# Perceiver layer on eight cores: three casts and one split of the expert weights move inside the MLP stage

## The chip, the cores and the metric

The kernel runs as one program on the 8 cores of one Trainium2 chip. Each core works on its own 128 tokens (two sequences of 64) and reads all weights from HBM itself; the cores exchange nothing. The metric is the device time of the slowest core, in microseconds (us), so a change counts only where it changes the core that ends last.

## The reference, cut to what matters

Three blocks follow one another, each added to the residual `x`: cross attention over a context of 512 keys, a cosine attention with a gelu MLP, and a routed feed-forward with 32 experts. The last two parts are those that matter here:

```python
# MLP of the second block: 512 -> 2048 -> 512
mlp = jnp.dot(jax.nn.gelu(jnp.dot(y, W1) + b1), W2) + b2
# third block: one expert of 32 per token, 512 -> 128 -> 512
logits = x_flat @ router_w.T + router_b
routed_idx = jnp.argmax(logits, axis=-1)
h = jax.nn.relu(x_flat @ w1 + b1)          # for every expert
out = jax.nn.relu(h @ w2 + b2)             # the routed one is kept
```

The kernel computes all 32 experts for all tokens and keeps the routed one. It does so with split operands: a float32 value is written as a rounded high part plus a low part (value minus high part), and a product is made of three matmuls (low times high, high times low, high times high). So every weight that takes part in such a product needs one cast (the high part) and one subtraction (the low part) after it has landed.

## The kernel before, in words

Each engine has a program of its own, written out by hand in issue order; semaphores join them. An engine waits at the first instruction whose semaphore is not there yet, and everything behind it on that engine waits too.

**The MLP stage.** The 2048 hidden columns come in four groups (`gq` 0 to 3). TensorE runs up 0, up 1, down 0, up 2, down 1, up 3, down 2, down 3 (`mlp_up`, line 1016 for its matmuls, and `mlp_down`, whose three matmuls are lines 788 to 790). Between the up and the down product of a group stand four gelus on ScalarE (line 436), a cast of the 512 hidden columns on ScalarE (line 439, semaphore `hid_hi`) and the matching subtraction on VectorE (line 685 calls the helper of line 462, semaphore `hid_lo`). Down 3 is done in two column halves; VectorE adds each half to the residual (lines 692 and 696), takes the layer norm's statistics, and writes the centred tokens (line 702), which TensorE transposes (line 798). The router's product (line 1044), the choice of expert on VectorE (lines 714 to 724) and the expert stage (line 1059 and lines 788 to 790) follow.

**The expert pieces.** The experts' weights come as 16 pieces of 1 MB, each 128x2048, piece 0 to piece 15. SyncE issues their loads in order (line 159). ScalarE casts every piece (`expert_high`, line 431). The low part is VectorE's for pieces 0, 2, 4, 6, 10 and 14 (`expert_low`, line 670, helper line 462) and GpSimd's for the others (helper line 223, in blocks of 512 columns for pieces 1 and 3, of 1024 later). Pieces 0 to 5 are cast already during the MLP stage, behind the gelu groups; pieces 2 to 5 also wait for a down product to free their room (`dn_mm`; piece 5 for the last one). GpSimd splits pieces 1 and 3 in the MLP stage, raises the variance to its power (line 227) and then waits for the routing (`route_ok`, set by line 724) before it goes on with piece 5 and the rest.

**Loads behind the splits.** The load of piece 7 waits for the low part of piece 0, that of piece 8 for piece 1, that of piece 9 for piece 2, and so on, in SyncE's order.

Of the kernel before, what the change touches and what calls it, by code (L numbers as in the profile page):

```python
# [40 lines left out]
def build(nc, x, ctxT, Wq, Wk, Wv, Wo, WQK, WV, WO, W1, W2, E1, E2, e2, columns, rows, consts, out):  # L41
    from contextlib import ExitStack
    with ExitStack() as ctx:
# [256 lines left out]
        def _(act):  # L300
# [121 lines left out]
            def expert_high(j):  # L422
                act.wait_ge(S[f"ex_in{j % EX_SLOTS}"], 16 * (j // EX_SLOTS + 1))
                if j < 2:
                    act.wait_ge(S["wo2_mm"], 2)
                elif j < 6:
                    act.wait_ge(S["dn_mm"], j - 1 + (j == 5))
                else:
                    kind, i = PIECES[j - 6]
                    act.wait_ge(S[("eup_mm", "edn_mm")[kind]], i + 1)  # L430
                a.copy(ex[j][:, 0], ex_raw[j]).then_inc(S["ex_hi"], 1)  # L431

            for gq in range(MLP_G):
                act.wait_ge(S["up_mm"], gq + 1)
                for c in range(4):
                    ins = a.activation(hF[:, gq, c * P:(c + 1) * P], UP[gq][:, c * P:(c + 1) * P], ACT.Gelu_apprx_tanh, bias=b1[:, 4 * gq + c:4 * gq + c + 1])
                ins.then_inc(S["gelu_ok"], 1)
                act.wait_ge(S["gelu_ok"], gq + 1)
                a.copy(hid[gq][:, 0], hF[:, gq].rearrange("p (c n) -> p c n", c=4)).then_inc(S["hid_hi"], 1)  # L439
                for j in ((), (0, 1), (2, 3), (4, 5))[gq]:  # L440
                    expert_high(j)
            act.wait_ge(S["t_mm"], 5)
            a.copy(fT[:, 0:2], bank[0][:, HALF[0]].rearrange("p (k n) -> p k n", k=2)).then_inc(S["fT_act"], 1)
# [14 lines left out]
        def _(dve):  # L458
            d = nc.vector

            def low(dst, src, hi):
                return d.tensor_tensor(dst, src, hi.bitcast(F32), ALU.subtract)  # L462
# [205 lines left out]
            def expert_low(j):  # L668
                dve.wait_ge(S["ex_hi"], j + 1)
                low(ex[j][:, 1], ex_raw[j], ex[j][:, 0]).then_inc(S["ex_lo_dve"], 1)  # L670
# [12 lines left out]
            for gq in range(MLP_G):  # L683
                dve.wait_ge(S["hid_hi"], gq + 1)
                low(hid[gq][:, 1], hF[:, gq].rearrange("p (c n) -> p c n", c=4), hid[gq][:, 0]).then_inc(S["hid_lo"], 1)
                if gq in (1, 2):
                    expert_low(2 * gq - 2)


            dve.wait_ge(S["dn_mm"], MLP_G)  # L690
# [478 lines left out]
```

## Time and profile before

| what | us |
|---|---|
| median of 3 runs | 189.42 (187.87 to 189.47) |
| profiled execution, device time | 190.29 |
| its span, slowest core (core 2) | 188.4 |
| spans of cores 0 to 7 | 180.8, 184.9, 188.4, 180.7, 182.9, 183.2, 182.6, 187.8 |
| TensorE busy on core 2 | 170.0 (90%) |
| GpSimd busy | 123.3 (65%) |
| VectorE busy | 110.9 (59%) |
| ScalarE busy | 89.9 (48%) |

The span runs from the first to the last instruction of a core; what the device time has beyond it lies around the program. The busy shares are averages over stages with different limits, and the profile page describes core 2 alone; the other cores are read with the same views. Times in the rows count from the start of each core's span. PEclk is the granted share of TensorE's full clock: 1.00 is 2.4 GHz and 0.50 is 1.2 GHz.

### The profile page before, as it was taken

To read this page: it belongs to the slowest core of one execution; us is meant where nothing else is said; L and a number is where in the kernel's file an instruction comes from. 1 tells how busy PE (TensorE), PEld (TensorE's weight loads), DVE (VectorE), ACT (ScalarE), POOL (GpSimd) and SP (SyncE) were. 2 spreads that over 40 slices of the span, in tenths; PEclk is the share of its full clock that TensorE was granted. 3 is DMA by queue.
4 is the path that set the end of the run, shared out by engine and by line. 5 is a ranking of instruction groups with operands and counts; after the bars stand their busy time and mean duration, and the time that the engine had idled before them with its cause. 6 is when DMAs were issued, how large, how long until landed. Compare 5 with 4: busy or idle time off the path is not lost.

```text
span 188.4 us, 3160 instructions; the slowest of 8 cores (180.7 to 188.4 us)
## 1 busy us (share of the span) xinstructions
PE 170.0 (90%) x1256; PEld 138.9 (74%) x1256; DVE 110.9 (59%) x228; ACT 89.9 (48%) x138; POOL 123.3 (65%) x90
## 2 busy tenths in 40 slices
PE   7898999899989998979979999649899999999793
PEld 7567667677748886759969899449668788878472
DVE  0555564425674447999830464524797279939931
ACT  4326171534753497912387359562355566740000
POOL 0000990993248991048089999990199999999960
PEclk9999999999999999999978999966999999999999
DMA  5899999202424067099950999999956996000001
GB/s 148 227 328 308 306 334 353 108 3 43 186 45 181 0 188 261 12 275 299 317 237 0 292 306 296 327 353 358 317 217 212 323 339 230 0 0 0 3 0 56
DMA packets 7118, 36.68 MB, mean 195 GB/s; under 512 B 800, under 2 KB 1312, under 8 KB 3264
## 3 DMA queue, kind: packets, MB, share of 16 engines
q1 hardware_dynamic: 7104, 36.49, 59.6%
q8 instruction: 10, 0.16, 0.4%
q14 instruction: 4, 0.03, 0.1%
HBM read 36.22 MB, written 0.26 MB: 194 GB/s over the span
## 4 chain that ended last, share of the span: by engine, by line
PE 50%; DMA 18%; DVE 14%; POOL 7%; ACT 6%; issue 2%; SPq 1%; DVEq 0%; POOLq 0%
PE psum L1059 12%; DMA plain_arena<-E 8%; PE psum L788 8%; PE psum L790 7%; PE psum L789 7%; DMA plain_arena<-W 6%; DVE split_arena L462 5%; PE psum L1016 5%; DMA plain_arena<-Wk 4%; POOL split_arena L223 4%; DVE split_arena L754 2%; PE psum L855 2%; PE psum L867 2%; PE psum L923 2%; POOL split_arena L220 2%
## 5 line engine op out<-in xcount | busy, mean ns | idle before, releaser
L223 POOL TENSOR_TENSOR split_arena<-plain_arena,split_arena 128x512 fp32r<-128x512 f32 (+1 forms) x53 | 96.2, 1850 | 16.9 <-DVE plain_arena L627 11.5
L462 DVE TENSOR_TENSOR split_arena<-plain_arena,split_arena 128x512 fp32r<-128x512 f32 (+2 forms) x29 | 40.6, 1411 | 27.5 <-ACT split_arena L439 15.6
L788 PE MATMUL psum<-split_arena 128*128 128x512 f32 (+1 forms) x120 | 46.7, 389 | 6.8 <-DVE split_arena L462 4.5
L789 PE MATMUL psum<-split_arena 128*128 128x512 f32 (+1 forms) x120 | 44.5, 371 | 0.0
L790 PE MATMUL psum<-split_arena 128*128 128x512 f32 (+1 forms) x120 | 44.4, 370 | 0.0
L431 ACT CAST split_arena<-plain_arena 128x2048 fp32r<-128x2048 f32 x16 | 30.6, 1910 | 22.9 <-PE psum L1059 10.3
L788 PEld LDWEIGHTS psum<-split_arena 128*128 128x128 f32 x120 | 23.7, 197 | 15.5 <-DVE split_arena L462 5.0
L790 PEld LDWEIGHTS psum<-split_arena 128*128 128x128 f32 x120 | 23.7, 198 | 3.6
L789 PEld LDWEIGHTS psum<-split_arena 128*128 128x128 f32 x120 | 23.8, 198 | 2.9
L1059 PE MATMUL psum<-split_arena 128*128 128x512 f32 x96 | 23.2, 394 | 0.0
L1059 PEld LDWEIGHTS psum<-split_arena 128*128 128x128 f32 x96 | 17.7, 188 | 4.3 <-issue 0.8
L233 POOL TENSOR_SCALAR plain_arena<-plain_arena,exp_recips 128x512 f32<-128x512 f32 x16 | 10.8, 698 | 14.2 <-DVE exp_recips L512 14.2
L227 POOL TENSOR_TENSOR rstd<-rstd,minus_half 128x1 f32<-128x1 f32 x5 | 2.8, 559 | 21.8 <-DVE rstd L478 21.8
L1016 PE MATMUL psum<-plain_arena 128*128 128x128 f32 x128 | 16.5, 294 | 0.6 <-ACT plain_arena L385 0.6
L1016 PEld LDWEIGHTS psum<-plain_arena 128*128 128x128 f32 x128 | 16.3, 209 | 1.0 <-issue 0.8
L330 ACT ACTIVATE plain_arena<-psum,minus_max 128x512 f32<-128x512 f32 x16 | 10.8, 686 | 8.6 <-DVE minus_max L517 8.6
L754 DVE SCALAR_TENSOR_TENSOR split_arena<-psum,constant_columns,split_arena 128x256 fp32r<-128x256 f32 x32 | 13.0, 473 | 0.1
L809 PE MATMUL psum<-ones 128*128 128x128 f32 x76 | 10.9, 306 | 1.0 <-POOL ones L251 1.0
L517 DVE TENSOR_REDUCE minus_max<-psum 128x1 f32<-128x512 f32 x16 | 10.0, 682 | 2.5 <-PE psum L855 2.5
L809 PEld LDWEIGHTS psum<-ones 128*128 128x128 f32 x76 | 10.6, 223 | 1.0 <-POOL ones L251 1.0
L220 POOL TENSOR_SCALAR split_arena<-plain_arena 128x512 fp32r<-128x512 f32 (+2 forms) x7 | 7.5, 1069 | 4.9 <-DMA plain_arena<-ctxT 4.3
L390 ACT CAST split_arena<-plain_arena 128x2048 fp32r<-128x2048 f32 x4 | 7.6, 1896 | 5.4 <-DMA plain_arena<-W 5.4
(118 smaller groups left out, 189.5 us busy)
## 6 DMA issues: line engine op xcount, KB each, us to landing
plain_arena<-E SPq DMA_DIRECT2D x16, 1024.0 KB, 10.1
plain_arena<-W SPq DMA_DIRECT2D x8, 1024.0 KB, 7.6
plain_arena<-WO SPq DMA_DIRECT2D x2, 1024.0 KB, 11.2
plain_arena<-WV SPq DMA_DIRECT2D x2, 1024.0 KB, 12.5
plain_arena<-ctxT SPq DMA_DIRECT2D x6, 256.0 KB, 8.5
plain_arena<-Wq SPq DMA_DIRECT2D x1, 1024.0 KB, 9.9
plain_arena<-Wo SPq DMA_DIRECT2D x1, 1024.0 KB, 13.9
plain_arena<-Wk SPq DMA_DIRECT2D x3, 256.0 KB, 5.9
```

What stands on the lines that cost most here:

```text
L220: return g.tensor_scalar(dst, src, 1.0, 1.0, ALU.mult, ALU.mult)
L223: return g.tensor_tensor(dst, src, hi.bitcast(F32), ALU.subtract)
L233: g.tensor_scalar(probs[:, hp], probs[:, hp], rs[:, hp:hp + 1], 1.0, ALU.mult, ALU.mult).then_inc(S["norm_ok"], 1)
L431: a.copy(ex[j][:, 0], ex_raw[j]).then_inc(S["ex_hi"], 1)
L462: return d.tensor_tensor(dst, src, hi.bitcast(F32), ALU.subtract)
L754: ins = d.scalar_tensor_tensor(out=hid[i % 4][:, :, e], in0=idx.unsqueeze(1).to_broadcast([P, 2, P]), scalar=enum[:, 4 * i + e:4 * i + e + 1],
L788: mm(dst, w[1], m[0], start=first, stop=False)
L789: mm(dst, w[0], m[1], start=False, stop=False)
L790: return mm(dst, w[0], m[0], start=False, stop=last)
L809: mm(bank[b][:, 0:P], ones[:], ones[:], start=True, stop=True)
L1016: ins = mm(UP[gq][:, c * P:(c + 1) * P], w1_raw[gq][:, k, c * P:(c + 1) * P], fT[:, k], start=i == 0, stop=i == KD - 1)
L1059: ins = mm(UP[i % 4], xT[:, sx, k], ex[j][:, se, k], start=se == 1 and k == 0, stop=sx == 1 and k == KD - 1)
```

## The change

ScalarE's casts of pieces 0 to 5 keep their order, but their places between the gelu groups change: none, one, two and three behind groups 0, 1, 2 and 3, where it was none, two, two and two. On VectorE the split of piece 2 moves from behind the hidden split of group 2 to behind that of group 3, the last one; the split of piece 0 keeps its place behind that of group 1.

```diff
@@ -437,7 +437,7 @@
                 a.copy(hid[gq][:, 0], hF[:, gq].rearrange("p (c n) -> p c n", c=4)).then_inc(S["hid_hi"], 1)
-                for j in ((), (0, 1), (2, 3), (4, 5))[gq]:
+                for j in ((), (0,), (1, 2), (3, 4, 5))[gq]:
                     expert_high(j)
@@ -683,8 +683,8 @@
                 low(hid[gq][:, 1], hF[:, gq].rearrange("p (c n) -> p c n", c=4), hid[gq][:, 0]).then_inc(S["hid_lo"], 1)
-                if gq in (1, 2):
-                    expert_low(2 * gq - 2)
+                if gq in (1, 3):
+                    expert_low(gq - 1)
```

## Rows read from the trace of the kernel before

**Rows 1.** Spans and mean granted TensorE clock of three of the eight cores.

```profile
core 0: 180.8 us, clock 0.997
core 2: 188.4 us, clock 0.973
core 7: 187.8 us, clock 0.973
```

**Rows 2.** Chain of waits, core 2, MLP stage: start, length, what.

```profile
105.67 14.41 DMA plain_arena<-E
120.11 1.90 ACT split_arena L431
122.01 1.05 ACT plain_arena L436 x4
...
123.73 1.40 DVE split_arena L462
...
130.70 0.44 DVE plain_arena L696
```

**Rows 3.** ScalarE's timeline, core 2: start, length, instruction, idle before and releaser.

```profile
112.05 1.92 ACT L431 CAST split_arena<-plain_arena 128x2048 fp32r<-128x2048 f32 x1 [1.91 <-DMA plain_arena<-E]
...
115.55 1.89 ACT L431 CAST split_arena<-plain_arena 128x2048 fp32r<-128x2048 f32 x1
```

**Rows 4.** TensorE's timeline, core 2: up 2, up 3, first matmul of down 3.

```profile
107.87 3.73 PE L1016 MATMUL psum<-plain_arena 128*128 128x128 f32 x32
...
114.17 3.73 PE L1016 MATMUL psum<-plain_arena 128*128 128x128 f32 x32
...
125.17 0.58 PE L788 MATMUL psum<-split_arena 128*128 128x256 f32 x1 [4.53 <-DVE split_arena L462]
```

**Rows 5.** One stretch, core 2: busy PE, PEld, DVE, ACT, POOL; PEclk, DMA share, GB/s.

```profile
124.00:128.00 4.00, 2.83 (x13) 2.83 (x14) 1.12 (x1) 1.50 (x1) 3.48 (x3) 0.50 1.03 344
```

**Rows 6.** Line 159, core 2: issues of pieces 4 and 5, time to landing.

```profile
L159 SPq DMA_DIRECT2D plain_arena<-E x2: 328/482/637, 111.6 to 112.0; - x2
DMA to landing us min/median/max: 10.8/11.9/13.0
```

**Rows 7.** VectorE's timeline, core 2: split of piece 2, route.

```profile
117.48 3.10 DVE L462 TENSOR_TENSOR split_arena<-plain_arena,split_arena 128x2048 fp32r<-128x2048 f32 x1 [0.19 <-ACT split_arena L431]
...
135.94 0.30 DVE L724 TENSOR_SCALAR route<-constant_columns,expert_no,rstd 128x32 f32<-128x32 f32 x1
```

**Rows 8.** GpSimd's timeline, core 2: split of piece 3, and of the pieces after the route.

```profile
122.08 5.39 POOL L223 TENSOR_TENSOR split_arena<-plain_arena,split_arena 128x512 fp32r<-128x512 f32 x4 [0.38 <-ACT split_arena L431]
...
136.32 45.90 POOL L223 TENSOR_TENSOR split_arena<-plain_arena,split_arena 128x1024 fp32r<-128x1024 f32 x16 [3.63 <-DVE route L724]
```

**Rows 9.** VectorE's timeline, core 0, MLP stage to the route.

```profile
112.31 3.38 DVE L462 TENSOR_TENSOR split_arena<-plain_arena,split_arena 128x2048 fp32r<-128x2048 f32 x1 [1.13 <-ACT split_arena L431]
117.38 1.25 DVE L462 TENSOR_TENSOR split_arena<-plain_arena,split_arena 128x512 fp32r<-128x512 f32 x1 [1.69 <-ACT split_arena L439]
120.41 0.69 DVE L692 TENSOR_TENSOR plain_arena<-psum,plain_arena 128x512 f32<-128x512 f32 x1 [1.78 <-PE psum L790]
...
121.85 0.43 DVE L696 TENSOR_TENSOR plain_arena<-psum,plain_arena 128x256 f32<-128x256 f32 x1 [0.28 <-PE psum L790]
...
128.32 0.30 DVE L724 TENSOR_SCALAR route<-constant_columns,expert_no,rstd 128x32 f32<-128x32 f32 x1
128.53 2.28 DVE L462 TENSOR_TENSOR split_arena<-plain_arena,split_arena 128x2048 fp32r<-128x2048 f32 x1
```

**Rows 10.** Core 7: VectorE's split of piece 14, TensorE behind it, GpSimd beside it.

```profile
167.11 7.60 DVE L462 TENSOR_TENSOR split_arena<-plain_arena,split_arena 128x2048 fp32r<-128x2048 f32 x1
...
126.93 4.58 PE L1059 MATMUL psum<-split_arena 128*128 128x512 f32 x12
...
176.34 0.79 PE L788 MATMUL psum<-split_arena 128*128 128x512 f32 x1 [4.83 <-DVE split_arena L754]
...
158.39 14.17 POOL L223 TENSOR_TENSOR split_arena<-plain_arena,split_arena 128x1024 fp32r<-128x1024 f32 x6
```

## The prediction, made before the changed kernel ran

> **What bounds the kernel now.** I read the spans of all cores first. The slowest is core 2; core 7 stands 0.6 us behind it, and core 0 ends 7.6 us earlier than core 2 [rows 1]. Eight cores run one program, so the question is what the two late ones have that core 0 lacks, and it is a different thing in each.
>
> Core 2's chain of waits shows its part. In the MLP stage it runs over the landing of piece 3, ScalarE's cast of it, the last gelu group, the hidden cast and VectorE's split [rows 2], and then down 3. The reader is to see that the gelus at 122.01 do not wait for TensorE: up 3 was done at 114.17 + 3.73 = 117.90 [rows 4]. They wait because piece 3's cast stands ahead of them on ScalarE, and piece 3 lands at 105.67 + 14.41 = 120.08. So TensorE idles 4.53 us before down 3 [rows 4], and behind that its granted clock is 0.50 [rows 5], the 1.2 GHz level: from the first matmul of down 3 to the second residual add it takes 130.70 - 125.17 = 5.53 us.
>
> Core 0 has its pieces earlier. Its hidden split of group 3 starts at 117.38, the second residual add at 121.85 [rows 9]. With 1.25 us for that split, down 3 there takes 121.85 - 118.63 = 3.22 us.
>
> From the choice of expert on, both cores look the same: 188.4 - 135.94 = 52.5 us on core 2 [rows 1, 7] and 180.8 - 128.32 = 52.5 us on core 0 [rows 1, 9]. GpSimd fills that stage with 16 instructions in 45.90 us, begun right behind the route [rows 8]. What moves the route moves the end by as much.
>
> Core 7's lateness lies behind its route. Its MLP stage looked like core 0's in the same view, but the split of piece 14 on VectorE took 7.60 us beside GpSimd's six instructions, and TensorE idled 4.83 us for it [rows 10]. The same split costs 2.28 us at the best moment [rows 9].
>
> **The change on core 2, step by step.** Nothing is added or removed: three casts and one split stand elsewhere.
>
> Gelu group 2 loses piece 1's cast ahead of it. Up 2 ends at 107.87 + 3.73 = 111.60 [rows 4], and ScalarE is idle until 112.05 [rows 3], so the group starts then at the latest. Gelus and hidden cast take 123.73 - 122.01 = 1.72 us [rows 2], to 113.8 at most; the casts of pieces 1 and 2 follow (1.92 and 1.89 us; both have landed, since the latter ran at 115.55 without idle time [rows 3]), to 117.6. Up 3 is then the last condition of gelu group 3, at 117.9, not 122.0.
>
> From the gelus to the first matmul of down 3 it took 125.17 - 122.01 = 3.16 us, so down 3 starts at 121.1, 4.1 us earlier. TensorE's stall shrinks to about half a microsecond. Core 0, whose mean clock is 0.997 [rows 1], does down 3 at full clock, so I take its 3.22 us: 5.53 - 3.22 = 2.3 us less. The second add could be at 124.3, 6.4 us earlier.
>
> The moved split gives part of it back. VectorE did piece 2 in 3.10 us at 117.48 [rows 7], where nobody waited for it. Now it starts at 121.1, ahead of the first residual add, which is ready at half of down 3, 122.7. Its price lies between 2.28 and 3.38 us [rows 9]. The low end applies while GpSimd is idle, and on core 2 GpSimd waits for piece 3's cast until 122.08 [rows 8]; I take 2.28, so VectorE is free at 123.4. The first add and its sums keep the second add back by 121.85 - 120.41 = 1.44 us or less [rows 9], so that one stands at 124.8 (125.9 with 3.38).
>
> Behind it core 2 has 135.94 - 130.70 = 5.24 us to the route [rows 2, 7], core 0 128.32 - 121.85 = 6.47 us [rows 9]. The difference is GpSimd: on core 2 it was idle from 127.5, having finished piece 3 (122.08 + 5.39 [rows 8]); on core 0 it was still splitting. After the change GpSimd's work stays where it is, because piece 3's landing sets it, and core 2's norm falls beside it. I take 6.47: route at 131.3, 4.6 us earlier. The bounds are 4.6 + 1.2 = 5.8 with the quiet norm, and 4.6 - 1.1 = 3.5 with the dear split.
>
> Casts of pieces 3, 4 and 5 now stand in a row ahead of the token copy that the router needs. Piece 3: 120.1 to 122.0. Pieces 4 and 5 land at 111.6 + 10.8 = 122.4 and 112.0 + 13.0 = 125.0 [rows 6]. Piece 5's cast runs to 126.9; the copy is due behind the transposes, at 124.8 + 1.3 for sums and mean + some 1.5, about 127.6. That is cover of 0.7 us; if piece 5 lands later than that, it is what is late next. SyncE's load of piece 9 waits for piece 2's split, 3 us later than now, but its queue still holds four loads whose landings take 10 to 14 us, and ScalarE casts piece 9 only in the expert stage: nothing.
>
> **The sum.** Core 2: 188.4 - 4.6 = 183.8. Around its span the profiled execution has 190.29 - 188.4 = 1.9 us: 185.7. That execution stands 0.9 us above the median of the runs, 189.42; a median execution would give 184.8 if the saving is the same. I forecast 185.5.
>
> **The cores with early pieces lose a little.** On core 0 only the split of piece 2 matters: it falls from behind group 2, where it cost nothing (112.31 to 115.69 [rows 9]), between the hidden split and the first add. The hidden split ends at 118.63 or up to half a microsecond earlier (piece 3's cast stood ahead of its gelus too); plus 3.38 that is 121.5 to 122.0, against 120.41 for the first add. The second add is late by about as much less what it had to spare: some 1 us, span 181.8. That core does not decide.
>
> **A rule weighed.** Rows 10 show that a VectorE split can be passed by: GpSimd's instructions there last 14.17/6 = 2.36 us each, and 7.60 us is 2.28 of work and 5.3 of waiting, more than two of them. The Trainium skill (SBUF — State Buffer, section "SBUF: two separate sides") says that whichever of the two engines starts first holds the shared port pair for its whole instruction and the other blocks. Read as a wait for one instruction, this would make the split at most 2.36 + 2.28 = 4.6 us, and core 7 would end about 3 us earlier; the trace agrees with the blocking, not with one instruction as its limit.
>
> **Rivals.** *The collision stays (0.29).* Core 7's loss is none of the MLP stage's. If in most executions some early core has it, its span becomes 187.8 plus most of the 1 us of the late add: 188.5, device time 190.4, or 0.5% above the median shown. For it: core 7 alone holds the time at 189.7 already, near two of the three runs. Against it: one core in eight has it, and it needs an arrival late in a GpSimd instruction; before it, core 7's first 12 expert matmuls took 4.58 us, at half clock, which shifted VectorE against GpSimd.
>
> *The late add brings the collision to a late core (0.17).* This ends slower. Now TensorE goes idle sooner before the norm (down 3 begins earlier, the norm later, by 1.5 us on core 0). A lower clock at the first expert matmuls becomes more likely on every core, core 2 included, which so far came through with its norm undisturbed. Price: 7.60 - 2.28 = 5.3 on VectorE, and behind it a stretch at half clock; on core 7 together 187.8 - 180.8 = 7.0 us. Core 2 would end at 183.8 + 7.0 = 190.8, device time 192.7. It decides from 5.6 us on such a core (191.3 - 185.7).
>
> *Nothing changes (0.04).* Where piece 2 lands as late as piece 3 did here, the cast of piece 2 holds gelu group 3 instead. On core 2 it has 0.3 us to spare; loads that run 3 us later would undo most of the saving: 188 to 190.
>
> **How the numbers follow.** The stall is gone from core 2 and no collision decides: 0.50, at 185.5, own range 184.2 (quiet norm, median execution) to 187.2 (dear split, half clock in the router). The forecast is this case. A measurement of this kernel tells about 1% from no change, 187.5 to 191.3. Faster: 0.50 plus 0.01 of the last rival, 0.51. Same: 0.29 plus 0.03, and 0.01 of the slower case, 0.33. Slower: 0.16. The range for 8 in 10 takes the first case and the staying collision: 184.2 to 190.6.
>
> **What would show it.** On every core: gelu group 3 right behind up 3, with no piece landing as its releaser. Down 3 behind a gap under 1 us and at clock 1.00. The split of piece 2 between the hidden split of group 3 and line 692, 2.3 to 3.4 us long, and line 692 released by it, not by TensorE. Span minus route of 52.5 on the slowest core; if it is about 59, a collision decides, and I would look for a VectorE split over 7 us. If line 443's copy waits for piece 5's cast, my cover of 0.7 us was wrong. If gelu group 3 still waits for a load, the first step is wrong and the saving is absent.

## The result, and the profile after

The changed kernel took 191.92 us (median of 8 runs, 190.49 to 204.6) against 189.44 us before on the same chip (8 runs, 187.87 to 202.14). The ratio is 1.0138, interval 1.0093 to 1.0182: **slower by 1.4%**, a small loss but clear of the noise, outside my range and on the other side. The ratio compares the fast executions alone, without the three above 201 us (two of the kernel before, one of the changed one). In that one of the changed kernel, 204.6 us, a single core is late: 202.8 us, the others 184.0 to 188.6. The profiled execution took 190.49 us.

The spans of all cores come first; they answer to [rows 1].

```profile
core 0: 185.8 us, clock 0.948
core 2: 188.7 us, clock 0.937
core 7: 187.7 us, clock 0.941
```

Core 2 is where it was, 188.7 against 188.4, and core 0 is 5.0 us later. The clocks are what to look at: 0.91 to 0.97 on every core in all eight executions, where the profile before had 0.973 to 0.998. So the MLP stage is read next, for what was predicted of it. Timelines of core 2 of the changed kernel, ScalarE, then VectorE, then GpSimd (start, length, instruction, idle before and releaser):

```profile
121.16 1.14 ACT L436 ACTIVATE plain_arena<-psum,bias_columns 128x128 f32<-128x128 f32 x4 [2.03 <-PE psum L1016]
...
122.86 3.71 ACT L431 CAST split_arena<-plain_arena 128x2048 fp32r<-128x2048 f32 x2
...
122.99 2.89 DVE L462 TENSOR_TENSOR split_arena<-plain_arena,split_arena 128x512 fp32r<-128x512 f32 x2 [6.64 <-ACT split_arena L439]
125.92 0.69 DVE L692 TENSOR_TENSOR plain_arena<-psum,plain_arena 128x512 f32<-128x512 f32 x1
...
127.52 0.42 DVE L696 TENSOR_TENSOR plain_arena<-psum,plain_arena 128x256 f32<-128x256 f32 x1 [0.45 <-PE psum L790]
...
128.75 2.18 DVE L702 TENSOR_SCALAR plain_arena<-plain_arena,bn_mean_var 128x256 f32<-128x256 f32 x2
...
134.33 0.30 DVE L724 TENSOR_SCALAR route<-constant_columns,expert_no,rstd 128x32 f32<-128x32 f32 x1
...
124.84 5.94 POOL L223 TENSOR_TENSOR split_arena<-plain_arena,split_arena 128x512 fp32r<-128x512 f32 x4 [2.46 <-ACT split_arena L431]
```

The stall of [rows 4] is gone. Gelu group 3 is released by TensorE, right behind up 3, and no landing stands ahead of it; it is so on all 8 cores. Line 692 follows the split of piece 2 without idle time. From the end of up 3 (121.1) to the route it takes 13.2 us; I had 117.9 to 131.3, 13.4. (Two misses nearly cancel in that: 6.4 us to the second add where I had 6.9, and 6.8 from there where I had 6.5.) But up 3 ends 3.2 us later than I had it, and behind the route stand 188.7 - 134.33 = 54.4 us, not 52.5. Together 3.2 - 0.2 + 1.9 = 4.9 us, which is 188.7 less my 183.8.

Both go with the clock. The view of stretches, same core (busy PE, PEld, DVE, ACT, POOL; PEclk, DMA share, GB/s):

```profile
16.00:31.00 15.00, 15.00 (x98) 10.88 (x97) 7.25 (x14) 6.92 (x16) 8.91 (x9) 0.86 0.98 321
31.00:50.00 19.00, 18.51 (x221) 14.31 (x221) 9.09 (x20) 7.32 (x18) 10.90 (x11) 0.96 0.32 116
...
102.00:117.00 15.00, 14.12 (x87) 12.88 (x87) 5.73 (x4) 8.96 (x18) 13.80 (x9) 0.86 0.88 268
117.00:124.00 7.00, 7.00 (x43) 6.52 (x43) 1.01 (x2) 4.94 (x8) 4.97 (x4) 0.81 1.02 336
```

From 16 to 31 us, where not a line has changed, the granted clock averages 0.86, and in the up and down products it is 0.81. That is neither 1.00 nor the 0.50 of [rows 5]. In the profile of before all eight cores have 1.00 from 16 to 50 us and from 102 to 117. Up 3 takes 4.45 us in the timeline at 0.81, against 3.73 [rows 4]. On five cores (1, 2, 3, 5 and 7) the span less the route is 54.4 to 54.8 us, and their first expert matmuls run at 0.50; on the other three it is 52.4 to 52.5 us. Core 1 shows it:

```profile
130.00:134.00 4.00, 4.00 (x12) 3.32 (x13) 2.97 (x8) 0.00 (x0) 1.53 (x1) 0.50 0.96 342
```

Two questions follow. Does the change bring the 0.81, or the chip? And what is the change worth at either clock?

### The profile page after: what moved, and what is told of

It reads as the page before. It is cut to its first block, busy times and chain, and to the rows that moved or that the text cites. A ratio compares the mean times of both kernels' runs of the same rounds, so it can differ in the third digit from the quotient of the medians.

```text
span 188.7 us, 3160 instructions; the slowest of 8 cores (184.7 to 188.7 us)
## 1 busy us (share of the span) xinstructions
PE 174.1 (92%) x1256; PEld 142.2 (75%) x1256; DVE 109.2 (58%) x228; ACT 89.6 (47%) x138; POOL 119.9 (64%) x90
## 4 chain that ended last, share of the span: by engine, by line
PE 56%; DVE 20%; DMA 8%; POOL 7%; ACT 5%; issue 2%; SPq 1%; DVEq 0%; POOLq 0%
PE psum L1059 13%; PE psum L788 9%; PE psum L790 8%; PE psum L789 8%; DVE split_arena L462 7%; PE psum L1016 5%; DMA plain_arena<-ctxT 4%; POOL split_arena L223 4%; DMA plain_arena<-W 4%; PE psum L855 2%; DVE split_arena L754 2%; PE psum L867 2%; PE psum L923 2%; POOL split_arena L220 2%; ACT plain_arena L330 1%
## 5 line engine op out<-in xcount | busy, mean ns | idle before, releaser
L223 POOL TENSOR_TENSOR split_arena<-plain_arena,split_arena 128x512 fp32r<-128x512 f32 (+1 forms) x53 | 95.1, 1827 | 21.5 <-DVE plain_arena L627 11.5
L462 DVE TENSOR_TENSOR split_arena<-plain_arena,split_arena 128x512 fp32r<-128x512 f32 (+2 forms) x29 | 36.9, 1292 | 30.0 <-ACT split_arena L439 17.3
L788 PEld LDWEIGHTS psum<-split_arena 128*128 128x128 f32 x120 | 23.8, 198 | 9.7 <-issue 3.6
L790 PEld LDWEIGHTS psum<-split_arena 128*128 128x128 f32 x120 | 23.9, 199 | 3.7
L789 PEld LDWEIGHTS psum<-split_arena 128*128 128x128 f32 x120 | 23.9, 199 | 3.1
L1059 PE MATMUL psum<-split_arena 128*128 128x512 f32 x96 | 26.2, 432 | 0.0
L1059 PEld LDWEIGHTS psum<-split_arena 128*128 128x128 f32 x96 | 20.1, 212 | 4.9 <-issue 0.8
L809 PEld LDWEIGHTS psum<-ones 128*128 128x128 f32 x76 | 10.2, 218 | 1.0 <-POOL ones L251 1.0
## 6 DMA issues: line engine op xcount, KB each, us to landing
plain_arena<-Wq SPq DMA_DIRECT2D x1, 1024.0 KB, 10.2
```

The costliest lines, as they stand in the source:

```text
L223: return g.tensor_tensor(dst, src, hi.bitcast(F32), ALU.subtract)
L788: mm(dst, w[1], m[0], start=first, stop=False)
L789: mm(dst, w[0], m[1], start=False, stop=False)
L790: return mm(dst, w[0], m[0], start=False, stop=last)
L809: mm(bank[b][:, 0:P], ones[:], ones[:], start=True, stop=True)
L1059: ins = mm(UP[i % 4], xT[:, sx, k], ex[j][:, se, k], start=se == 1 and k == 0, stop=sx == 1 and k == KD - 1)
```

## The experiments

In the expectations, theory A says that 0.81 belongs to the chip and the hour and meets either kernel. Theory G says that the loss comes from GpSimd: piece 3's cast now stands behind gelu group 3, so GpSimd splits it later and is still at it when the norm comes. Other theories are put in words where they are used. I call a core **at full clock** when its mean granted clock is 0.968 or more, and **held** when it is under 0.86. The experiments ran later, on two chips (e and h on one, f and g on the other; whether one of them is that of the first comparison is not known). There nearly every core was clearly the one or the other. The expectations name times from the first comparison, 185 to 192 us; with held cores every kernel took 195 us or more, so what counts is how the kernels of one series differ.

**The kernel before, and the changed kernel, again.** No edit in either.

> The kernel before, unchanged, profiled beside the others. In the profile of the changed kernel every core has stretches at a granted clock of 0.81, some of them before 50 us, where no line was changed; in the profile of before no core has one. If the 0.81 stretches belong to the chip and the hour (theory A), they appear here too, on most cores, with mean clocks of 0.93 to 0.96. If the change causes them (theory B), all cores have mean clocks of 0.97 to 1.00 here, as in the first profile of before. Time about 189 either way if A costs both kernels alike.

> The changed kernel again, on the same chip as the parts. Expected: 1.01 times before, 191 to 192 us. Theory A (chip clock): stretches at 0.81 again, or none if the chip has none in e1. Theory B: stretches at 0.81 here and none in e1. In either case gelu group 3 starts right behind up 3 on all cores, and the first residual add (line 692) comes right behind VectorE's split of piece 2.

Before took 196.62 us here (also 196.62 in the 7 runs beside it), 7 us more than in the first comparison. The changed kernel took 198.10 (185.52 to 200.33, 6 runs). Spans of e1's profiled execution, the kernel before:

```profile
core 0: 193.3 us, clock 0.842
core 5: 194.3 us, clock 0.844
core 6: 182.3 us, clock 0.990
```

Six of eight cores of the *unchanged* kernel are held, so A stands: the 0.81 needs no change. And one execution of the changed kernel, the one profiled, met no held core at all and took 185.52 us. Its spans, and core 2's timelines:

```profile
core 0: 181.1 us, clock 0.998
core 2: 183.1 us, clock 0.991
core 7: 183.7 us, clock 0.981
```

```profile
118.18 1.14 ACT L436 ACTIVATE plain_arena<-psum,bias_columns 128x128 f32<-128x128 f32 x4 [0.48 <-PE psum L1016]
...
120.00 3.31 DVE L462 TENSOR_TENSOR split_arena<-plain_arena,split_arena 128x512 fp32r<-128x512 f32 x2 [5.54 <-ACT split_arena L439]
123.23 0.68 DVE L692 TENSOR_TENSOR plain_arena<-psum,plain_arena 128x512 f32<-128x512 f32 x1
...
124.33 0.42 DVE L696 TENSOR_TENSOR plain_arena<-psum,plain_arena 128x256 f32<-128x256 f32 x1
...
125.57 1.62 DVE L702 TENSOR_SCALAR plain_arena<-plain_arena,bn_mean_var 128x256 f32<-128x256 f32 x2
...
130.59 0.30 DVE L724 TENSOR_SCALAR route<-constant_columns,expert_no,rstd 128x32 f32<-128x32 f32 x1
```

On core 2 this is the forecast's case: gelu group 3 at 118.2 (I had 117.9), the second add at 124.3 (124.8), the route at 130.6 (131.3), 52.5 us behind it, a span of 183.1 (183.8). That the device time, 185.52 us, meets my 185.5 is partly luck. Core 7 sets it, with up 3 done at 115.13: one of the cores with early pieces, of which I had said that they don't decide. Its route comes at 129.12 and 54.6 us stand behind it, with the clock at 0.50 from 128 to 131 us. And it is one execution of six: for a late core at full clock the mechanism is as I said, but that case is not the usual one.

**One part alone.** Only the casts moved (e3, and f4 on another chip):

```diff
-                for j in ((), (0, 1), (2, 3), (4, 5))[gq]:
+                for j in ((), (0,), (1, 2), (3, 4, 5))[gq]:
```

Only the split moved (e4):

```diff
-                if gq in (1, 2):
-                    expert_low(2 * gq - 2)
+                if gq in (1, 3):
+                    expert_low(gq - 1)
```

> Only ScalarE's casts move (1, 2 and 3 behind groups 1, 2 and 3); VectorE splits piece 2 behind group 2 as before. Theory 1 (the late add is what the change loses): the stall of late cores is gone as in the changed kernel, line 692 is released by TensorE again, so 1 to 2 us faster than the changed kernel and no slower than before, 186 to 189 us. Theory 2 (the loss is elsewhere, in the casts' order or the clock): as slow as the changed kernel, 191 to 192 us. Here piece 2 is cast only behind gelu group 2 and piece 1, so on cores with early pieces VectorE's split of piece 2 may still run when the hidden group 3 arrives: down 3 up to 1 us later there.

> Only VectorE's split of piece 2 moves behind the last hidden split; ScalarE's casts stand as before. Theory 1: the stall of late cores stays and the late add is added, about 1 us slower than before on cores with early pieces, 190 to 191.5 us, the slowest of the four. Theory 2: like before, 189.4 us, within half a per cent.

> Only the casts move. On undisturbed cores in e3 down 3 started 4.0 us behind gelu group 3, in e2 (both moves) 3.1 to 3.2 us; from up 3 to the route it took 13.4 us in e3 on every undisturbed core, 12.4 to 14.0 in e2. Expected in undisturbed executions: 185.5 to 187, between the changed kernel and before; the route 13.4 us behind up 3 on all undisturbed cores again.

Casts only: 197.45 us (196.88 to 197.79) and 198.46 (197.74 to 199.34). Split only: 197.82 (196.59 to 200.54). Each part alone costs about as much as both together. So e3's theory 1, that the late add is the whole loss, is out: without the moved split the kernel is still slower than before. (No execution of f4 was free of held cores; on its two traced cores at full clock the route came 13.4 and 13.5 us behind up 3, as expected.) The costs differ in kind. With the split alone, GpSimd is still busy on pieces 1 and 3 when VectorE comes to the hidden split and piece 2, and a held core pays there (core 2; the view joins the two splits in one row under the shape of the first):

```profile
127.00 4.72 DVE L462 TENSOR_TENSOR split_arena<-plain_arena,split_arena 128x512 fp32r<-128x512 f32 x2 [5.71 <-ACT split_arena L439]
131.65 0.68 DVE L692 TENSOR_TENSOR plain_arena<-psum,plain_arena 128x512 f32<-128x512 f32 x1
```

The two splits take 4.72 us, where the changed kernel took 2.89 with GpSimd idle for most of them, and the first add waits for them. With the casts alone the adds are on time and the norm is late: on the eight traced held cores of e3 and f4 line 696 starts 6.4 us behind up 3, as in the kernel before, and line 702 takes 1.5 us instead of 0.6. So the costs don't add: moving the casts empties GpSimd for just the time of the moved split, and fills it for the norm.

**Where a held core loses.** Both kernels once more, on one chip.

> The kernel before once more, for the clock of its cores in this hour. In the first profile of before no core had a stretch at a granted clock of 0.81; in e1 six of eight cores had it throughout. Theory A (the chip's state, not the kernel): if the changed kernel in f2 has 0.81 stretches, this one has them too. Theory B (the change calls for them): this one is free of them, 187.9 to 190.3 us, where f2 is not.

> The changed kernel in five rounds against the kernel before. Where no core has a 0.81 stretch I expect 185 to 186.5 us against 188 to 190 for before (e2 had one such execution, 185.52). Theory A: the times of both kernels fall into the same groups, and within the undisturbed group the changed kernel is 1.5 to 2.5% faster. Theory B: the changed kernel is in the disturbed groups more often than before, and its median is 1 to 1.5% higher although its undisturbed executions are faster.

Before 196.62 us (11 runs; 196.69 in f1 itself), changed 198.32 (197.41 to 199.39, 6 runs). No execution of either was free of held cores, so f2's forecast of 185 to 186.5 us could not be tested here. A held core of the kernel before (core 3), ScalarE, VectorE and GpSimd:

```profile
121.27 1.90 ACT L431 CAST split_arena<-plain_arena 128x2048 fp32r<-128x2048 f32 x1 [0.43 <-DMA plain_arena<-E]
124.66 1.14 ACT L436 ACTIVATE plain_arena<-psum,bias_columns 128x128 f32<-128x128 f32 x4 [1.50 <-PE psum L1016]
...
131.02 0.42 DVE L696 TENSOR_TENSOR plain_arena<-psum,plain_arena 128x256 f32<-128x256 f32 x1 [0.45 <-PE psum L790]
...
132.25 0.61 DVE L702 TENSOR_SCALAR plain_arena<-plain_arena,bn_mean_var 128x256 f32<-128x256 f32 x2
...
136.49 0.30 DVE L724 TENSOR_SCALAR route<-constant_columns,expert_no,rstd 128x32 f32<-128x32 f32 x1
...
126.61 5.47 POOL L223 TENSOR_TENSOR split_arena<-plain_arena,split_arena 128x512 fp32r<-128x512 f32 x4
```

And a held core of the changed kernel (core 1):

```profile
124.73 1.14 ACT L436 ACTIVATE plain_arena<-psum,bias_columns 128x128 f32<-128x128 f32 x4 [2.03 <-PE psum L1016]
...
126.44 3.71 ACT L431 CAST split_arena<-plain_arena 128x2048 fp32r<-128x2048 f32 x2
...
131.09 0.42 DVE L696 TENSOR_TENSOR plain_arena<-psum,plain_arena 128x256 f32<-128x256 f32 x1 [0.45 <-PE psum L790]
...
132.33 2.18 DVE L702 TENSOR_SCALAR plain_arena<-plain_arena,bn_mean_var 128x256 f32<-128x256 f32 x2
...
138.14 0.29 DVE L724 TENSOR_SCALAR route<-constant_columns,expert_no,rstd 128x32 f32<-128x32 f32 x1
...
128.42 5.94 POOL L223 TENSOR_TENSOR split_arena<-plain_arena,split_arena 128x512 fp32r<-128x512 f32 x4 [2.46 <-ACT split_arena L431]
134.32 0.59 POOL L227 TENSOR_TENSOR rstd<-rstd,minus_half 128x1 f32<-128x1 f32 x1
```

Read the first of the two on ScalarE. Piece 3's cast ends at 123.17 and up 3 at 124.6, so the gelus wait for **TensorE**: at 0.81 the kernel before has next to no stall to remove. On all sixteen traced held cores of it (e1, f1, h1) gelu group 3 starts within 0.5 us of up 3's end. In the same execution core 0, at full clock, has the stall: up 3 done at 117.08, piece 3's cast from 119.37, the gelus behind it, and TensorE idle before down 3:

```profile
121.18 1.13 ACT L436 ACTIVATE plain_arena<-psum,bias_columns 128x128 f32<-128x128 f32 x4
...
124.44 0.58 PE L788 MATMUL psum<-split_arena 128*128 128x256 f32 x1 [4.62 <-DVE split_arena L462]
```

The load comes when HBM brings it; the products come when the clock lets them. At full clock the load is late, at 0.81 it is not.

Then compare the second adds: 131.02 and 131.09, the same. In the kernel before GpSimd goes from piece 1 to piece 3 without a gap, at 126.61, and is done at 132.08, just as the mean is there; line 702, the centring, takes 0.61 us. In the changed kernel GpSimd waits 2.46 us for piece 3's cast, its four instructions run from 128.42 to 134.36, line 702 takes 2.18 us, and the second add to the route takes 7.05 us instead of 5.47: 1.6 us later, all of it in line 702. The other traced held cores agree. Means of the sixteen of the kernel before and of the eight of the changed one (f2, h2): up 3 to the second add 6.6 and 6.4 us, so the late add costs nothing there; the second add to the route 5.5 and 7.4, of which line 702 is 0.6 and 2.2; behind the route 56.9 and 57.0.

**Pooled by core.** The slowest core hides what the others do, so I took every core of all executions whose spans and clocks are listed:

| kernel | at full clock: cores, mean us, longest | held: cores, mean us |
|---|---|---|
| before | 127, 183.63 ± 0.21, 189.6 | 234, 193.88 ± 0.05 |
| changed | 77, 181.95 ± 0.16, 189.2 | 90, 195.50 ± 0.08 |
| casts only | 38, 182.48 ± 0.24, 186.7 | 74, 195.23 ± 0.10 |
| split only | 16, 183.92 ± 0.43, 188.0 | 32, 195.41 ± 0.15 |

(± is the standard error, with every core taken as independent. Cores between the two, those of the first comparison among them, are not in it.) Of the cores at full clock 48 of 127 ended above 184.0 us with the kernel before, and two of 77 with the changed one. So the change gains 1.7 us on a mean core at full clock, more on the late ones, and it loses 1.6 us on a held core, as much as line 702 lost. In each of the series e, f and h, taken alone, the loss on held cores is 1.4 to 1.8 us and the gain at full clock 1.3 to 1.6. Some core is held in nearly every execution of the experiments, and it is 10.2 us behind the others in the kernel before and 13.6 in the changed one, so it sets the time: 198.32 - 196.62 = 1.7 us.

**The half clock behind the norm.** Extra matmuls of ones around the norm (f3), in the changed kernel:

```diff
-            keep_warm(KEEP_WARM - 4, 0)
-            turn_tokens("t_mm", 4, bank[0], bank[6])
+            keep_warm(KEEP_WARM, 0)
+            turn_tokens("t_mm", 4, bank[0], bank[6], 3)
+            keep_warm(2, 7)
```

(The last argument puts three of them between the two pairs of transposes.)

> The changed kernel, with 9 more matmuls of ones on TensorE around the norm ahead of the router: 4 behind down 3, 3 between the two pairs of token transposes, 2 behind them. They leave out nothing of the computation. Theory: the half clock in the router and the first expert products comes from the idle time that the late add opens (gaps of about 0.4, 0.8 and 0.6 us behind a longer one). Filled, no core has a 0.50 stretch there; on the two cores that had one of 6.8 us in e2 this is worth 2.5 us (span 183.6 to 181), on the slowest core as far as core 2's late loads allow: 1 us less than f2, about 0.5%. Rival: the half clock stays, or the extra matmuls delay the transposes; same as f2 or up to 0.5 us slower.

197.77 us (197.24 to 198.27, 8 runs), where f2 had 197.41 to 199.39: not the 1 us that I expected. None of the six cores at full clock in its profile had a 0.50 stretch in the router any more, and the mean at full clock is 181.72 us (26 cores), 0.2 better, which the error of 0.26 covers. Held cores stay at 195.46. The stretch is real and not what made the kernel slower here.

**Who splits piece 3.** If the loss is GpSimd's late piece 3, giving that piece to VectorE, and piece 2 to GpSimd, must quiet the norm (g1). Two others keep the pieces but move casts: piece 1's back behind group 1 (g2), and piece 3's back ahead of gelu group 3 (g3). The last (g4) is g1 with f3's matmuls. Against the kernel before, g1 is:

```diff
-DVE_PIECES = 0, 2, 4, 6, 10, 14
+DVE_PIECES = 0, 3, 4, 6, 10, 14
-                for j in ((), (0, 1), (2, 3), (4, 5))[gq]:
+                for j in ((), (0, 1), (2,), (3, 4, 5))[gq]:
-                if gq in (1, 2):
-                    expert_low(2 * gq - 2)
+                if gq in (1, 3):
+                    expert_low((0, 3)[gq // 2])
```

The casts of g2 are `((), (0, 1), (2,), (3, 4, 5))`, those of g3 `((), (0,), (1, 2, 3), (4, 5))`, both with the moved split of the changed kernel.

> The changed kernel, but GpSimd splits pieces 1 and 2 in the MLP stage and VectorE pieces 0 and 3 (piece 3 behind the last hidden split), with the casts of pieces 0 and 1 behind group 1, 2 behind group 2, and 3, 4 and 5 behind group 3. Theory G (at a granted clock of 0.81 the changed kernel loses 1.7 us because GpSimd waits 1.8 and 2.5 us for the casts of pieces 1 and 3, ends 2.3 us later, and line 702 and the power run into it): here GpSimd never waits for a cast behind the last group, ends before the norm, line 702 takes 0.6 us on every core instead of 1.6 to 2.2, and line 702 to the route 4.0 to 4.2 us instead of 5.0 to 6.5. Cores held at 0.81: VectorE's split ends at cast 3 plus 2.3 us, 1.1 us behind the point where line 692 could start, so mean span 194.6 (before 193.8, changed 195.5). Cores at full clock: 181 to 183.5, no worse than the changed kernel. Rival A (the late add is the loss): as slow as the changed kernel at 0.81, 195.5, since the add comes later still.

> The changed kernel with piece 1 cast behind group 1 again (0 and 1, then 2, then 3, 4 and 5). Theory G says which of GpSimd's two waits counts: it now gets piece 1 at once, but piece 3 only behind the last gelu group, as in the changed kernel, where its second wait was 2.5 us. On cores held at 0.81 it would start piece 3 at the same time as in the changed kernel and end as late: mean span 195.5, line 702 again about 2 us long. If the first wait counts instead, 193.8 to 194.5.

> The changed kernel with piece 3 cast behind group 2 (0, then 1, 2 and 3, then 4 and 5). GpSimd waits for piece 1 (1.8 us) but not for piece 3. On cores held at 0.81: it ends about 1.3 us later than in the kernel before, just into line 702: mean span 194.3 to 195. On cores at full clock with late loads gelu group 3 waits for piece 3's cast again, as in the kernel before, with the stall of 4 to 5 us: maximum of the undisturbed cores 187 to 189, where the changed kernel had 184.0 and 186.3.

> g1 and the nine extra matmuls of ones around the norm of f3. At full clock f3 had no stretch at half clock in the router stage on any of its six undisturbed cores. Together: undisturbed cores 180 to 183, no core with a stretch of 0.50 between 115 and 135 us; cores held at 0.81 as g1 or up to 0.5 us above it, since the matmuls take longer there.

Before 196.66 (10 runs); g1 198.09 (196.95 to 198.95), g2 198.58 (197.11 to 199.37), g3 197.86 (196.95 to 204.22), g4 198.82 (197.72 to 201.5). Core 2 of g1, held, VectorE and GpSimd:

```profile
128.28 2.65 DVE L462 TENSOR_TENSOR split_arena<-plain_arena,split_arena 128x2048 fp32r<-128x2048 f32 x1 [0.65 <-ACT split_arena L431]
130.85 0.68 DVE L692 TENSOR_TENSOR plain_arena<-psum,plain_arena 128x512 f32<-128x512 f32 x1
...
133.13 0.61 DVE L702 TENSOR_SCALAR plain_arena<-plain_arena,bn_mean_var 128x256 f32<-128x256 f32 x2
...
119.17 12.90 POOL L223 TENSOR_TENSOR split_arena<-plain_arena,split_arena 128x512 fp32r<-128x512 f32 x8
```

GpSimd is done by 132.07 and line 702 is back at 0.61 us, as theory G says of held cores. (At full clock it is not: line 702 takes 1.62 us on three of the four traced.) But VectorE now has to wait for piece 3's cast before it can split; the first add stands at 130.85 and the second at 131.91, 0.9 us later than in f1, so part of the loss comes back another way. The held mean is 195.09, still 1.2 over before, where I had 194.6. In g4 line 702 takes 0.61 us too, but it takes 6.3 to 6.8 us from the second add to the route where g1's held cores took 5.4 to 5.7, and the held mean is 195.76; that the extra matmuls stand in front of what VectorE reads is my explanation and was not tested. In g2 the held mean is 195.97: with piece 1 cast early again the norm is as late, as theory G expects of its second wait.

In g3 piece 3 is cast early, and on held cores the norm is quiet (line 702 takes 0.6 us), yet their mean is 194.89, 1.0 over before. Here it is the late add that costs: GpSimd is still busy when VectorE comes to its two splits, as in e4, they take 4.3 to 4.5 us, and the second add stands 7.3 us behind up 3 instead of 6.4. So on a held core the moved split is free only while GpSimd is idle, and GpSimd is idle then only because piece 3's cast is late. At full clock the old stall is back in g3: a late core has gelus at 120.65 with up 3 done at 116.92, and the mean is 184.15. No place tried for piece 3's cast serves both cases.

**The loss put into the kernel before.** The last test takes the kernel before and makes only GpSimd late: ahead of piece 3 it waits until piece 4 is cast, which comes behind gelu group 3 (h3).

```diff
+                if j == 3:
+                    pool.wait_ge(S["ex_hi"], 5)
```

> The kernel before, for the clock of its cores beside h2 and h3. If some cores have 0.81 only in a part of the span, as in the first profile of the changed kernel, they should end between 186 and 190 us; without any such stretch 180 to 189; held throughout 193 to 195.

> The changed kernel. Undisturbed cores: mean 182.0, maximum 184 (before: mean 183.6, maximum 188 to 189). Cores held at 0.81: mean 195.5 (before 193.8). So 185.5 to 186.5 us against 188 to 190 where no core is held, and 1.0 to 1.7 us slower than before where one is.

> The kernel before with one wait more: GpSimd begins the split of piece 3 only when piece 4 is cast. Theory G (the loss at 0.81 is GpSimd's late split of piece 3, which line 702 and the power run into): on cores held at 0.81 GpSimd starts piece 3 at about 130 us instead of 124, ends at 135.5 (the changed kernel: 134.3), line 702 takes 1.6 to 2.2 us instead of 0.6, line 702 to the route 6 to 7 us instead of 4.2, and the mean span there is 195.5 to 196.5 instead of 193.8, as slow as the changed kernel or slower though nothing on ScalarE or VectorE moved. On undisturbed cores piece 4 is cast before GpSimd is free: no difference, mean 183.6. Rival A (the late add): no loss anywhere, 193.8.

Before 196.64 (13 runs, 196.3 to 204.08), changed 198.02 (197.08 to 198.71, 9 runs). The ratio, 1.0055 with an interval of 0.9995 to 1.0114, does not settle by itself that the changed kernel is slower here; the held cores do. h3 took 198.05 (197.21 to 199.31), about the changed kernel's time, though two of its six executions were set by a core between full clock and held. Core 2 of h3, held (two lines were added, so line 704 is 702 above):

```profile
132.54 1.62 DVE L704 TENSOR_SCALAR plain_arena<-plain_arena,bn_mean_var 128x256 f32<-128x256 f32 x2
...
130.14 5.15 POOL L223 TENSOR_TENSOR split_arena<-plain_arena,split_arena 128x512 fp32r<-128x512 f32 x4 [3.09 <-ACT split_arena L433]
```

Held cores of h3 have a mean of 195.19 (30 cores), 1.3 over before and a little under the 195.5 that I expected; those at full clock 183.73 (16 cores), no change. On the six traced held cores the second add comes 6.4 us behind up 3, no later than before, and the route 6.7 us behind the add instead of 5.5. So GpSimd's late piece 3, with no edit on ScalarE or VectorE, costs a held core 1.3 of the 1.6 us.

h1 itself met something else: 201.49 us, set by a core that was not held (core 6, span 199.7, mean clock 0.949, and 1.00 from 16 to 117 us). VectorE's split of piece 10, 2.28 us when alone, and GpSimd beside it:

```profile
152.43 22.70 DVE L462 TENSOR_TENSOR split_arena<-plain_arena,split_arena 128x2048 fp32r<-128x2048 f32 x1
...
131.47 41.52 POOL L223 TENSOR_TENSOR split_arena<-plain_arena,split_arena 128x1024 fp32r<-128x1024 f32 x16 [3.63 <-DVE route L724]
```

The split ends at 175.13, 2.1 us after GpSimd's sixteen instructions. It is the collision of [rows 10], three times as long, in the kernel before. Executions set by one such core, with a mean clock of 0.93 to 0.96 and a span of 195.9 to 202.3 us, came five times in the 46 of the kernel before and once in the 21 of the changed one in the experiments (197.0 us), besides the 204.6 us of the first comparison. They are not in the table, and only h1's has a trace.

## Why the prediction was wrong

**What bounds the kernel.** The reading of [rows 2 to 4] was right for the execution it came from and for cores with late pieces at full clock. It was no reading of the kernel: on held cores the same code has next to no wait for piece 3. All eight executions of the changed kernel in the first comparison, and nearly all of either kernel in the experiments, were set by cores whose clock was below that of the profile before, and I took the clock of one profile as given. That is the first step that failed. It is in the sum as the start of gelu group 3 "at 117.9", as core 0's down 3 "at full clock" and as the 52.5 us behind the route. In the profile after, up 3 ended 3.2 us later than I had it and 1.9 us more stood behind the route, both with the clock below what I had taken.

**Gelus, stall and down 3.** Right for the order and the stall: gelu group 3 is behind up 3 on every core, no landing ahead, and at full clock it came at 118.18 against 117.9. Down 3 at clock 1.00 was wrong in the profile after, where it ran at 0.81.

**The moved split.** Priced 2.28 to 3.38 us, and line 692 released by it: right. Alone it took 2.28 us on all eight cores of the profile after and on four of e2, core 2 among them, and 3.38 us on the other four of e2.

**"After the change GpSimd's work stays where it is, because piece 3's landing sets it".** This is the second step that failed, and the one that turned the sign on held cores. It is piece 3's cast that sets it, and the cast moved from ahead of gelu group 3 to behind it. Where the landing is late the two places are nearly the same time. Where TensorE is late the cast waits for the gelus: on the held cores above GpSimd starts piece 3 at 128.42 instead of 126.61 and ends it at 134.36 instead of 132.08, almost at the end of the norm's centring. I had the price of a norm beside GpSimd, 6.47 - 5.24 = 1.2 us, and booked it on core 2 only as a reduction of a gain. Measured on held cores it is 1.6 us in line 702, 1.9 us from the second add to the route, with no gain to set it against.

**ScalarE's three casts in a row, SyncE's loads.** Costless for the token copy and the loads, as I had it; what the row of casts did to GpSimd is the step above. In the profile after, line 443's copy was released by TensorE (0.72 us idle), not by piece 5's cast. At full clock (core 2 of e2) it did wait for that cast: the copy came at 127.44, 1.0 us behind its transposes, so my cover of 0.7 us was gone. Nothing was lost yet, because VectorE's copy of the other half came at 127.72. Behind the route six of e2's eight cores had 52.4 to 52.6 us, so the later load of piece 9 cost nothing.

**Cores with early pieces.** I had a span of 181.8 for core 0; at full clock it was 181.1. That such a core does not decide was wrong in the one execution without held cores, where core 7 did, with 183.7 us.

**The rivals.** The collision stays: it is there, in h1, the kernel before, but the profile after was not set by it. The late add with a collision (0.17, the only case for slower): the sign came out by luck, since the place did not. No split of over 7 us was in the profile after; the part of it that showed is the half clock at the first expert matmuls, 1.9 to 2.3 us on five cores. I had no rival in which the slowest core's clock makes the removed wait void. The profile of before could have suggested one: the stall is up 3's end against a landing, 117.90 against 120.08, and TensorE, 90% busy, is what a lower clock delays. On the traced held cores of the kernel before up 3 ends at 124.9 us on average, behind that landing.

**The rule weighed.** In h1 a split of 2.28 us took 22.70, beside GpSimd instructions of 41.52/16 = 2.6 us each, so it waited for some eight of them. The Trainium skill (SBUF — State Buffer, section "SBUF: two separate sides") has whichever engine starts first hold the shared port pair for its whole instruction; the trace agrees with the blocking, and one instruction as the limit of the wait is ruled out here too.

**What stays open.** In the first comparison all cores of the changed kernel had mean clocks of 0.91 to 0.97 in all eight executions, with stretches at 0.81 in the one that was profiled, and the one profile of the kernel before had none. GpSimd's late piece was at work there too: line 702 took 2.2 to 2.4 us on all eight cores of the profile after, and 0.6 to 1.9 in the profile before. But the experiments had no such mixture of clocks, so how the measured 1.4% divides between that, the half clock and the granted clock itself stays open. That the change makes the 0.81 more frequent is not supported: of the cores in the table above, 234 of 361 were held with the kernel before (65%) and 90 of 167 with the changed one (54%). No version tried beats both kernels at both clocks. Before is best on held cores; the changed kernel, f3 and g2 are best at full clock, within their errors.

## What to carry to other kernels

A wait that a profile shows is the difference of two times, and the granted clock moves only one of them: before pricing its removal, price it at the slowest clock that the slowest core may be given, and ask whether the wait is there at all. When an instruction is moved to stand behind another, follow everything that reads its result, on every engine, and ask what released that reader before; "its load sets it" holds only where the load is the later of the two. A side of the change that was costless because of the wait (here GpSimd's late work) becomes the bill when the wait is not there.

## What the runs showed of the hardware

**A granted clock of 0.81, held by pairs of cores.** Cores 0 and 1, 2 and 3, 4 and 5, or 6 and 7 are at 0.81 from about 16 us on for most of the span, while others run at 1.00 (in e1 the pairs 0-1, 2-3 and 4-5, in f2 0-1 and 4-5). In all 125 executions of the experiments the two cores of a pair are both held or both not; which pairs are held changes from one execution to the next, and in two of the 125 none is. In f2, core 1 and core 2 of one die, same stretch:

```profile
16.00:50.00 34.00, 33.95 (x309) 25.96 (x307) 15.72 (x32) 13.19 (x32) 19.54 (x20) 0.81 0.63 207
```

```profile
16.00:50.00 34.00, 33.09 (x321) 24.92 (x319) 17.71 (x37) 16.23 (x40) 20.97 (x22) 1.00 0.62 207
```

It costs this kernel 193.88 - 183.63 = 10.2 us, six times what the change moves. The Trainium skill (TensorE: Matmul & The Clock Gate, Part 1: The HAM clock gate) says that a peak-current limiter takes a whole die to 13/16 of its clock once a third core of it runs dense matmuls. The trace agrees with the ratio, 0.81, and not with the whole die: four cores of a die run the same matmuls, and here two of them keep 1.00.

**VectorE passed by again and again.** 7.60 us [rows 10] and 22.70 us for a split of 2.28. In [rows 10] it ends at 174.71, and GpSimd's six instructions at 172.56; in h1 at 175.13, and the sixteen at 172.99. Both times that is 2.1 us behind GpSimd's last, about the split's length alone: nothing but the end of GpSimd's row let it in.
